# Expanding 64 rows to 128 with high and low parts: three float32r products in place of one float32 product

### What is the reference?

```python
q_hk  = (hidden_q @ Wq.T).reshape(B, S, H, K)              # H=16, K=128
q_big = rope(einsum('bshk,hkq->bshq', q_hk, w_kc_q))       # q: 384
q_r   = einsum('bshq,hqr->bhsr', q_big, W_qr)              # r: 64
k_r   = einsum('bld,hdr->bhlr', kv_r, W_kr)                # d: 128, r: 64
scores = einsum('bhsr,bhlr->bhsl', q_r, k_r)
# the kernel takes (q_r @ W_kr^T) first: 64 -> 128 rows, stored as "absorbed"
```

### What was edited?

The query of 64 rows is split in SBUF into a high float32r part (ScalarE's copy, which was there before) and a low part (a new subtraction on VectorE for every pair of units, after `rotate`). The weight of the expansion is split in the same way by two new GpSimd instructions for each head. The expansion then takes three float32r products for each unit in place of one float32 product. Its order alternates between the two units of the pair, which stand on rows 0 to 63 and on rows 64 to 127 of the array.

```diff
-    q_r = sb("q_r", [P, GT])
+    q_r = sb("q_r_parts", [P, 2, GT], F32R)
+    W_kr = sb("W_kr_parts", [P, HR, 2, DC], F32R)
...
                     if g == NG - 1 and h + HR < H:
+                        sp.wait_ge(kr_done, h + 1)
                         load_r(h + HR)
...
+        def split_kr(h):
+            high, low_part = W_kr[:, h % HR, 0, :], W_kr[:, h % HR, 1, :]
+            pool.wait_ge(r_got[h % HR], 16 * (h // HR + 1))
+            if h >= HR:
+                pool.wait_ge(spare_filled, use_number("e", last_unit(h - HR) // 2) + 1)
+            nc.gpsimd.tensor_copy(high, Wr[:, h % HR, 3 * R:]).then_inc(kr_high, 1)
+            pool.wait_ge(kr_high, h + 1)
+            nc.gpsimd.tensor_tensor(low_part, Wr[:, h % HR, 3 * R:], high.bitcast(F32), ALU.subtract).then_inc(kr_done, 1)
...
+        for h in range(HR):
+            split_kr(h)
...
+            if PAIRED < u < NU and units[u][1] == 3:
+                split_kr(units[u][0])
...
                 pe.wait_ge(q_r_ready, n + 1)
-                for e, to in ((0, bank[:, 7, 0:GT]), (1, out[:, 0:GT])):
-                    h = units[2 * n + e][0]
-                    mm = nc.tensor.matmul(to, Wr[e * R:(e + 1) * R, h % HR, 3 * R:], q_r[e * R:(e + 1) * R, :],
-                                          start=True, stop=True, tile_position=(e * R, 0))
+                pe.wait_ge(kr_done, max(units[2 * n][0], units[2 * n + 1][0]) + 1)
+                for at, (w_part, q_part) in enumerate(((0, 0), (0, 1), (1, 0))):
+                    for e, to in ((0, bank[:, 7, 0:GT]), (1, out[:, 0:GT])):
+                        h = units[2 * n + e][0]
+                        mm = nc.tensor.matmul(to, W_kr[e * R:(e + 1) * R, h % HR, w_part, :], q_r[e * R:(e + 1) * R, q_part, :],
+                                              start=(at == 0), stop=(at == 2), tile_position=(e * R, 0))
...
-                nc.scalar.copy(q_r[:, :], bank[:, 7, 0:GT]).then_inc(q_r_ready, 1)
+                nc.scalar.copy(q_r[:, 0, :], bank[:, 7, 0:GT]).then_inc(q_r_high, 1)
...
+        def q_r_rest(p):
+            dve.wait_ge(q_r_high, p + 1)
+            nc.vector.tensor_tensor(q_r[:, 1, :], bank[:, 7, 0:GT], q_r[:, 0, :].bitcast(F32), ALU.subtract).then_inc(q_r_ready, 1)
...
                 rotate(u - 1)
+            if u % 2 == 0 and 4 <= u < NU + 4:
+                q_r_rest(u // 2 - 2)
             if job is not None and 2 <= step < 6:
                 ternary(job, step - 2)
```

More of the change, by code:

```diff
@@ L249, in project @@
         sem("q_made"), sem("q_high_ready"), sem("qT_ready"), sem("big_made"), sem("part_done"))
-    summed, q_r_made, q_r_ready, eff_ready = sem("rope_summed"), sem("q_r_made"), sem("q_r_ready"), sem("eff_ready")
+    summed, q_r_made, q_r_high, q_r_ready, eff_ready = (
+        sem("rope_summed"), sem("q_r_made"), sem("q_r_high"), sem("q_r_ready"), sem("eff_ready"))
+    kr_high, kr_done = sem("kr_high"), sem("kr_done")
     w_got, w_totalled, w_step, w_low, w_tern, scale_kept = (
```

### What does the profiler show before the change?

One profiled execution on the slowest core, in us unless ns is written; L12 is line 12 of the kernel. 1 busy time (PEld: TensorE's weight loads), 2 busy tenths in 40 slices (PEclk: granted clock), 3 DMA queues, 4 the chain that ended last, 5 costly groups with the idle time before them and its releaser, 6 DMA issues. The chain is left out here.

```text
span 2035.5 us, 31768 instructions
## 1 busy us (share of the span) xinstructions
PE 1966.4 (97%) x9955; PEld 1524.0 (75%) x9955; DVE 1584.3 (78%) x3344; ACT 1042.6 (51%) x2390; POOL 1559.4 (77%) x1304
## 2 busy tenths in 40 slices
PE   6999999999999999899999999999999999988998
PEld 5667777767777777579998999899988888863443
DVE  6997888888877777687777877777777767649996
ACT  3433222222222222376666666666676656648996
POOL 3445777777776665599989999999998888836876
PEclk9999999999999999899999999999999999998999
DMA  4211333333321211344222122212221221136885
GB/s 131 73 51 66 97 90 93 97 90 91 90 70 49 74 50 45 105 131 136 61 58 73 54 61 59 72 47 68 68 63 49 66 67 48 42 94 137 167 171 131
DMA packets 242136, 167.13 MB, mean 82 GB/s; under 512 B 185370, under 2 KB 216500, under 8 KB 241076
## 3 DMA queue, kind: packets, MB, share of 16 engines
q1 hardware_dynamic: 241972, 165.12, 29.9%
HBM read 94.28 MB, written 48.24 MB: 70 GB/s over the span
## 5 line engine op out<-in xcount | busy, mean ns | idle before, releaser
L511 POOL TENSOR_TENSOR rope<-rope,rope_sin 128x448 f32<-128x448 f32 x384 | 448.1, 1182 | 270.3 <-DVE rope_sin L759 208.3
L1068 POOL TENSOR_SCALAR probs<-probs,r_sum 128x375 f32<-128x375 f32 x448 | 561.1, 1258 | 101.5 <-DVE r_sum L1289 100.9
L1283 DVE TENSOR_REDUCE neg_max<-bank 128x1 f32<-128x375 f32 x448 | 243.1, 543 | 170.2 <-PE bank L1107 167.1
L1195 ACT ACTIVATE probs<-bank,neg_max 128x375 f32<-128x375 f32 x448 | 260.1, 581 | 117.0 <-DVE neg_max L1283 116.4
L1203 ACT CAST pT<-bank 125x384 fp32r<-125x384 f32 x448 | 215.7, 481 | 153.6 <-PE bank L1114 148.3
L1293 DVE TENSOR_TENSOR pT<-bank,pT 125x384 fp32r<-125x384 f32 x448 | 245.5, 548 | 53.9 <-ACT pT L1203 53.4
L756 DVE TENSOR_TENSOR rope<-bank,cos_q_sb 128x448 f32<-128x448 f32 x384 | 237.2, 618 | 57.6 <-PE bank L519 56.3
L635 ACT CAST q_high<-bank 128x448 fp32r<-128x448 f32 x128 | 68.0, 532 | 318.3 <-PE bank L519 318.1
L1114 PE MATMUL bank<-ident,probs 128*125 128x128 f32 x1344 | 221.4, 274 | 7.1 <-DVE pT L1293 5.7
L1114 PEld LDWEIGHTS bank<-ident,probs 128*125 128x125 f32 x1344 | 207.1, 186 | 16.1 <-issue 15.4
L517 PE MATMUL bank<-xT,WqT 128*128 128x448 f32 x512 | 198.6, 388 | 11.0 <-DVE xT L705 6.6
(11 more groups left out here) (133 smaller groups left out, 4493.5 us busy)
## 6 DMA issues: line engine op xcount, KB each, us to landing
absorbed_scratch<-absorbed SPq DMA_DIRECT2D x128, 224.0 KB, 2.1
s_then_weights_then_keys<-absorbed_scratch SPq DMA_DIRECT2D x128, 224.0 KB, 3.6
s_then_weights_then_keys<-in_L_ffn_w SPq DMA_DIRECT2D x8, 1024.0 KB, 6.3
s_then_weights_then_keys<-in_x SPq DMA_DIRECT2D x32, 224.0 KB, 2.7
wo_then_x_rows<-in_x SPq DMA_DIRECT2D x28, 256.0 KB, 4.4
x_scratch<-wo_then_x_rows SPq DMA_DIRECT2D x28, 256.0 KB, 2.1
x_in<-x_scratch SPq DMA_DIRECT2D x28, 256.0 KB, 3.5
out<-out_rows SPq DMA_DIRECT2D x28, 256.0 KB, 2.4
```

What stands on the lines that cost most here:

```text
L511: nc.gpsimd.tensor_tensor(rope[:, v % RS, j, :], rope[:, v % RS, j, :], rope_sin[:, j, :], ALU.add).then_inc(summed, 1)
L1068: nc.gpsimd.tensor_scalar(probs[:, m % PR, :], probs[:, m % PR, :], r_sum[:, 1, m % LAG:m % LAG + 1], None, ALU.mult).then_inc(scaled, 1)
L1195: nc.scalar.activation(probs[:, m % PR, :], score_in(m), ACT.Exp, bias=neg_max[:, m % LAG:m % LAG + 1], accum_out=r_sum[:, 0, m % LAG:m % ...
L1283: nc.vector.tensor_reduce(neg_max[:, m % LAG:m % LAG + 1], score_in(m), AX.X, ALU.max, negate=True).then_inc(maxed, 1)
```

### What were the times without the change?

| what | value |
|---|---|
| median of 3 runs | 2036.5 us (2034.83 to 2041.16) |
| profiled execution, its own time | 2037.37 us |
| its span in the trace | 2035.5 us |
| mean granted TensorE clock | 0.992 of full speed |
| TensorE busy | 1966.4 us, 97% of the span |
| VectorE busy | 1584.3 us, 78% |
| ScalarE busy | 1042.6 us, 51% |
| GpSimd busy | 1559.4 us, 77% |
| expansion, float32 matmul records | 256, from 64.5 to 843.8 us |

### What did the forecast say?

The prediction took TensorE to bound the stage, busy 99.76 of 100 us. Minus 26 us from the shorter expansion and plus 5 us from VectorE's delays gave about minus 21 us, 2016 us, range 1999 to 2035.

### What happened to the run time?

Run time stayed within half a per cent, up by 0.32%.

The change made the kernel slower: 2043.77 us median (2041.23 to 2048.29, 16 runs) against 2037.38 us (2034.05 to 2041.9, 16 runs) of the kernel before. The ratio is 1.0032, with a 95% interval of 1.0025 to 1.0038, or 6.4 us. The profiled execution after took 2045.05 us, with a span of 2043.0 us and a mean granted clock of 0.990.

What follows compares the result with a forecast made beforehand.

Steps and rivals of the forecast that it cites:

- TensorE is the limit of this stage, so what it saves shortens it.: In this stage: TensorE busy 99.76 of 100 us, so time off its queue shortens the stage unless another engine takes over.
- The float32 records ran as three slots of 0.37 us: In the query expansion: four float32 records, halves partly overlapping, make three slots of 0.37 us, 1.12 in all.
- the six new products would hold TensorE for 0.75 us in place of 1.15: minus 26 us.: In the expansion: six float32r products take 0.75 us, 0.4 less than before; over 64 pairs minus 26 us.
- In some 16 steps that quantise, the subtraction pushes the low part of the query, plus 5 us.: In some 16 weight-quantising steps: VectorE's subtraction delays the query's low part by about 0.35 us each, plus 5 us.
- Most of the subtraction falls in VectorE's idle sixth and costs nothing.: On VectorE: 0.61 us more for each pair, some 39 us of busy time, most of it in idle time.
- The strongest way to the other side, products on the two halves that don't overlap.: In the expansion: six float32r products without overlap take 1.3 us; with VectorE's delays about 2050 us; slower given 0.12.

### Why was the prediction wrong?

The prediction was 2016 us, 21 us faster; the kernel took 2043.8 us, 6.4 us slower. The main cause of the measured outcome is the new subtraction on VectorE, at the place where the change put it in that engine's queue. Alone on the kernel before it cost 12.8 us (2050.35 us). With it left out, and the new products kept, the kernel took 2028.97 us, 8.6 us less than before. With the same subtractions kept but moved behind the low part of the next query, and the last but one into the last rotation, it took 2028.69 us. So the new products bring some 9 us, the subtraction at its place in the queue costs some 15 beside them, and the sum is what was measured.

- *TensorE is the limit of this stage, so what it saves shortens it.* Right where VectorE has room: in the stretch without quantising, units 90 to 127, 19 expansions each shorter by 0.147 us brought the stage forward by 2.79 us, all of the saving. Where the kernel also quantises, between units 24 and 90, it no longer held once the subtraction was there: the kernel lost 1.6 us with the subtraction alone and 1.2 with the new products beside it, so of the 4.85 us that they save there 0.4 came through.

- *The float32 records ran as three slots of 0.37 us, and the six new products would hold TensorE for 0.75 us in place of 1.15: minus 26 us.* This is the step that failed first: counted in the same way they held it for some 1.0 us. The starts of the single records show it (us; first of before, then of after):

```
before  427.329 last projection product
        427.627 427.633 | 428.107 428.113 | 428.579 enlargement
after   429.713 last projection product
        430.003 430.006 | 430.310 430.321 | 430.509 430.521 | 430.816 enlargement
```

  The two row halves already ran side by side in float32: records start in pairs, 6 ns apart, so there were two slots and not three. What I took for a third slot is change-over: the 1.15 us had some 0.4 us of it inside, and the 0.75 us left most of it out. A float32 slot of about 0.374 us (the distance of paired starts inside the reduction, 431.415 to 431.791, is 0.376) was seen as 0.480 and 0.472 us; a float32r slot of 0.200 us was seen as 0.307, 0.199 and 0.307; and the first record came 0.30 and 0.29 us after the last projection product, not 0.20. These additions of about 0.1 us stand wherever the work passes from the whole array to the halves or back, and they are the same before and after. What the change saves is the plain difference of slots: two times 0.374 less three times 0.200 is 0.148, and the distance between the neighbouring products fell from 1.250 to 1.103 us. So the term of 26 us was 64 times 0.147, or 9.4 us, in truth. The Trainium skill, in "TensorEngine Tiling (Array Packing)", Key Properties, says that tiles operate independently and that changing the tiling mode drains the engine; these starts agree with both, with pairs 3 to 12 ns apart and some 0.1 us at each change.

- *In some 16 steps that quantise, the subtraction pushes the low part of the query, plus 5 us.* Right in mechanism and about right in size: between units 24 and 90 the change lost 1.2 us net, though 33 expansions there gain 4.85, so the steps cost 6 us. By the starts of the products, 6.0 us more than in the trace without the subtraction stand there between the last product of an enlargement and the second product of the projection behind it. TensorE's waits for that low part rose from 11 to 23 in the stage.

- *Most of the subtraction falls in VectorE's idle sixth and costs nothing.* Wrong. Outside the quantising steps it cost 3.4 us up to unit 24 (2.7 lost, where 0.7 were gained without it) and 5.9 us behind the last unit (5.5 lost, where 0.4 were gained). Up to unit 24 it delayed VectorE's low part of the input: the transposes that wait for the bank waited 5.2 us with it and 3.3 without. Behind the last unit the expansion waited 3.27 us for a subtraction that stood behind the whole rotation of the last unit, and the next reduction took 4.50 us in place of 2.48 at a granted clock of 0.52. I read the steady state and looked neither at the filling nor at the draining of the pipeline. Together the subtraction cost 6 + 3.4 + 5.9, some 15.4 us; the products' 9 us are less.

- *The strongest way to the other side, products on the two halves that don't overlap.* It didn't happen; they overlap in full. The time given for it, some 2050 us, is near the measured one by chance: the kernel was slower for another reason than the one named.

How much of the loss at the end is the wait and how much the clock is only partly settled. With the last but one subtraction moved alone, the wait fell to 1.35 us, the clock still fell (4.17 us for the reduction), and the kernel took 2041.23 us, half of the loss there.

### What carries over to other kernels?

An operation on an engine with idle time is free only if what stands behind it in that engine's queue, and what waits for it, both have that much slack; ask where it stands, in the steady state and also in the filling and the draining, before asking how busy the engine is. Here moving the same operation behind a more urgent one, and at the end of the stage ahead of part of the last rotation, brought the kernel from 2043.77 to 2028.69 us. When a group of small products is to be replaced, take its cost from the starts of single records, apart from the change-over around them, since only the slots shrink.

### What did the runs show of the hardware that was not expected?

The clock fell in one trace and not in another after the same waits. With only the last but one subtraction moved, TensorE waited 1.35 us, ran the expansion, waited 0.82 us, and the reduction behind took 4.17 us at a mean granted clock of 0.57. With all subtractions moved it waited 1.34 us, ran the same, waited 0.82 us, and the reduction took 2.48 us. The window over that one:

```profile
831.00:833.40 2.40, 2.40 (x12) 0.84 (x12) 0.00 (x0) 0.17 (x1) 1.13 (x1) 1.00 0.50 191
```

So the clock can't be foretold from the length of the waits alone, and the price of a short wait near such a place is uncertain by some 2 us. The Trainium skill, in "TensorE: Matmul & The Clock Gate", Part 1, says that how many products of the same kernel run at the low clock varies from run to run; these two reductions fit that, though they are of two kernels.

VectorE's quantising operation also became longer: 1372 ns on average over the stage in the trace after, 1020 before and 1006 with all subtractions moved, on the same data. It made 11 of VectorE's 49 us more. The records show the neighbour: of the 32 in the trace after, 6 take 0.75 us, and each of the 26 longer ones ends 0.55 us after the end of a GpSimd operation that ended during it; the same 0.55 us stands behind all 15 longer ones before and all 24 with all subtractions moved. One of them in the trace before, with the GpSimd operations beside it:

```profile
420.35 3.37 POOL L511 TENSOR_TENSOR rope<-rope,rope_sin 128x448 f32<-128x448 f32 x3
...
422.49 1.78 DVE L743 SCALAR_TENSOR_TENSOR s_then_weights_then_keys<-s_then_weights_then_keys,w_scale 128x512 bf16<-128x512 f32 x1
```

It ends at 424.27, 0.55 us after the last of the three (423.72). By these records one that begins while a GpSimd operation runs ends 0.55 us after that one or the next, and never takes less than 0.75 us; so where it starts within GpSimd's work sets how long it takes. No run changed GpSimd's side, so this is read from the traces alone.
